# Sixteen graphs through a four-layer stack: who issues Q's first copies, where the third exponential stands, who writes the result's second half, and where V is computed in graph one

## The edit

Five parts. (1) Q's first copies: before graph one ScalarE issues nine of twelve, at each later boundary six of twelve. (2) The exponential of unit 2 stands ahead of unit 0's pT copy on ScalarE, and the row-sum pass (`dropped`) one turn later. (3) Rows 4 to 7 of the result go from GpSimd to ScalarE (4, 5) and VectorE (6, 7), in turn 2 of the next graph's attention. (4) In graph one alone, V is computed and copied ahead of the first scores, and two units' scores instead of four stand ahead of the loop. (5) The wait for W1 and W2 in split form moves from the prologue to the first product with W1.

```diff
+        def V_LATE(b):
+            return b > 0
@@ SyncE
-                    stack_q(b + 1, 1 - v, 0)
+                    stack_q(b + 1, 1 - v, 0, (0, 1))
...
-            stack_q(0, 0, 0)
+            stack_q(0, 0, 0, (G - 1,))
@@ GpSimd
-            def normalise_y(b):
-                pool.wait_ge(y_shift[1].sem, y_shift[1].at(b, 2))
-                for t in range(TPH, NT):
-                    nc.gpsimd.tensor_scalar(y_out[1][:, t - TPH, :], res[:, t, :], rstd[:, 0, t:t + 1],
-                                            neg_mean[:, 0, t:t + 1], ALU.mult, ALU.add).then_inc(y_done[1].sem, 1)
...
-                    if n == 5 and b > 0:
-                        normalise_y(b - 1)
@@ ScalarE, attention
                     if n == 0:
-                        if b == 0:
+                        if not V_LATE(b):
                             act.wait_ge(k_stacked.sem, k_stacked.at(0, NH * STACK))
+                            project_v(b, 2)
                         project_v(b, 0)
-                    if 1 <= n <= UNITS:
-                        u = n - 1
+                    def exponential(u):
...
+                    if 1 <= n <= UNITS and n != LAG + 1:
+                        exponential(n - 1)
                     if n == LAG:
-                        project_v(b, 2)
+                        if V_LATE(b):
+                            project_v(b, 2)
+                        exponential(LAG)
+                        if b > 0:
+                            normalise_y(b - 1, (4, 5))
...
-                    if n % TPH == 2 and n < UNITS:
+                    if n % TPH == 3 and n < UNITS:
@@ ScalarE, behind the last activation with W1
+                if has_next:
+                    act.wait_ge(k_stacked.sem, k_stacked.at(b + 1, NH * STACK))
+                    for r in (2, 3):
+                        for part, src in enumerate((q_hi[1 - v], q_hi[1 - v], q_lo[1 - v])):
+                            act.dma_start(qs[1 - v][HD * part:HD * (part + 1), 0, r::G, :].bitcast(F32),
+                                          src[HD * r:HD * (r + 1), :, 0:2 * P].bitcast(F32))\
+                                .then_inc(q_stacked[0].sem, 16)
@@ ScalarE, prologue
+            act.wait_ge(qk_lo.sem, qk_lo.at(0, 8))
+            for r in range(G - 1):
+                for part, src in enumerate((q_hi[0], q_hi[0], q_lo[0])):
+                    act.dma_start(...)   # as above, buffer 0
@@ VectorE
+            def normalise_y(b, ts):
+                dve.wait_ge(rstd_done[3][0].sem, rstd_done[3][0].at(b, 2))
+                for t in ts:
+                    nc.vector.tensor_scalar(y_out[1][:, t - TPH, :], res[:, t, :], mv[:, t, 0:1], rstd[:, 0, t:t + 1],
+                                            ALU.subtract, ALU.mult).then_inc(y_done[1].sem, 1)
...
+                if not V_LATE(b):
+                    project_v(b, 3)
+                    project_v(b, 1)
...
-                    if n in (1, LAG + 1):
+                    if V_LATE(b) and n in (1, LAG + 1):
                         project_v(b, 1 if n == 1 else 3)
+                    if n == LAG and b > 0:
+                        normalise_y(b - 1, (6, 7))
@@ TensorE
-                for n in range(NP):
+                first = NP if V_LATE(b) else LAG
+                for n in range(first):
                     unit_scores(n)
-                    project_v(b, n)
+                    if V_LATE(b):
+                        project_v(b, n)
                 for n in range(LAG, TURNS):
-                    if NP <= n < UNITS:
+                    if first <= n < UNITS:
                         unit_scores(n)
...
+                    if b == 0 and k == 0:
+                        pe.wait_ge(w12_lo_done, 2)
...
             pe.wait_ge(qk_lo.sem, qk_lo.at(0, 8))
+            for i in range(NP):
+                project_v(0, i)
             pe.wait_ge(consts, CONSTS)
             pe.wait_ge(weights_in, 16 * WEIGHT_DMAS)
-            pe.wait_ge(w12_lo_done, 2)
```

More of the change, by code:

```diff
@@ L878, in _ @@
                                      scale=q_scale[:, k // 2:k // 2 + 1]).then_inc(qk_hi.sem, 1)
+            act.wait_ge(qk_lo.sem, qk_lo.at(0, 8))
+            for r in range(G - 1):
+                for part, src in enumerate((q_hi[0], q_hi[0], q_lo[0])):
+                    act.dma_start(qs[0][HD * part:HD * (part + 1), 0, r::G, :].bitcast(F32),
+                                  src[HD * r:HD * (r + 1), :, 0:2 * P].bitcast(F32)).then_inc(q_stacked[0].sem, 16)
             act.wait_ge(weights_in, 16 * WEIGHT_DMAS)
@@ L1163, in batch @@
                 if not has_next:
[L1164 to L1167, removed]
+                    normalise_y(b, (6, 7))
             dve.wait_ge(wqk_hi_done, 1)
@@ L1280, in product_o @@
                     last.then_inc(y0_ps.sem, 1)
-                for n in range(NP):
+                first = NP if V_LATE(b) else LAG
+                for n in range(first):
                     unit_scores(n)
-                    project_v(b, n)
+                    if V_LATE(b):
+                        project_v(b, n)
                 for n in range(LAG, TURNS):
-                    if NP <= n < UNITS:
+                    if first <= n < UNITS:
                         unit_scores(n)
                     if n == LAG:
-                        pe.wait_ge(v_act.sem, v_act.at(b, 1))
-                        pe.wait_ge(v_dve.sem, v_dve.at(b, 1))
-                    if n == LAG + 1:
+                        pe.wait_ge(v_act.sem, v_act.at(b, 1 if V_LATE(b) else 2))
+                        pe.wait_ge(v_dve.sem, v_dve.at(b, 1 if V_LATE(b) else 2))
+                    if V_LATE(b) and n == LAG + 1:
                         pe.wait_ge(v_act.sem, v_act.at(b, 2))
-                    if n == AV_LAG:
+                    if V_LATE(b) and n == AV_LAG:
                         pe.wait_ge(v_dve.sem, v_dve.at(b, 2))
```

## The computation

```python
def layer0(x, adj):                 # x [16,1024,256], adj [16,1024,1024]
    q, k, v = heads(x @ W_q.T), heads(x @ W_k.T), heads(x @ W_v.T)   # 8 heads of 32
    s = q @ k.T / sqrt(32) + adj * W_e          # W_e: one number per head
    s = where(adj != 0, s, -inf)
    return merge(softmax(s) @ v) @ W_o.T
x = layernorm(x + layer0(x, adj))
x = layernorm(x + softplus(xn @ W_self + (I - s_out*adj*s_in) @ xn @ W_neigh))  # xn = norm(x)*gamma+beta
x = layernorm(x + (x + relu(adj @ h @ W_rel + b_rel + h @ W_root)))             # h = norm(x)*gamma+beta
x = layernorm(x + (relu(((1 + eps) * x + adj @ x) @ W1 + b1) @ W2 + b2))
```

## Baseline

| | before |
|---|---|
| median of 3 runs | 4633.41 us |
| profiled execution | 4633.51 us |
| span of its profile | 4631.7 us |
| TensorE matmul (PE) busy | 4548.6 us, 98% |
| VectorE (DVE) busy | 3417.2 us, 74% |
| ScalarE (ACT) busy | 2870.7 us, 62% |
| GpSimd (POOL) busy | 2591.3 us, 56% |
| mean granted clock of TensorE | 0.996 |

### One profiled run, no edit

One profiled execution on the slowest core, in us unless ns is written; L12 is line 12 of the kernel. 1 busy time (PEld: TensorE's weight loads), 2 busy tenths in 40 slices (PEclk: granted clock), 3 DMA queues, 4 the chain that ended last, 5 costly groups with the idle time before them and its releaser, 6 DMA issues.

```text
span 4631.7 us, 109967 instructions
## 1 busy us (share of the span) xinstructions
PE 4548.6 (98%) x43776; PEld 3832.7 (83%) x43776; DVE 3417.2 (74%) x6647; ACT 2870.7 (62%) x5895; POOL 2591.3 (56%) x2533
## 2 busy tenths in 40 slices
PE   7999999999999999999999999999999999999998
PEld 5888888888888888888888888888788887988887
DVE  6859677596876958769597695966859678596784
ACT  6739467394773837648386483855838558394682
POOL 6548275482844728447294572935629366392652
PEclk8999999999999999999999999999999999999999
DMA  5132041320413204132141321314213042230410
GB/s 161 58 91 88 10 140 49 92 88 10 142 47 101 79 16 141 42 101 81 27 133 38 109 80 39 118 33 117 72 47 115 29 121 68 54 112 24 126 54 10
DMA packets 199981, 354.47 MB, mean 77 GB/s; under 512 B 26416, under 2 KB 127536, under 8 KB 199472
## 3 DMA queue, kind: packets, MB, share of 16 engines
q1 hardware_dynamic: 199472, 347.45, 24.4%
HBM read 104.08 MB, written 16.78 MB: 26 GB/s over the span
## 4 chain that ended last, share of the span: by engine, by line
PE 89%; DVE 5%; SPq 2%; ACT 1%; POOL 1%; issue 1%; DMA 1%; DVEq 0%; ACTq 0%; POOLq 0%
PE psum L1332 21%; PE psum L1309 11%; PE psum L1204 10%; PE psum L1268 10%; PE psum L1205 10%; PE psum L1206 10%; PE psum L1371 5%; PE psum L1277 2%; PE psum L1232 2%; PE psum L1254 2%; PE psum L1395 2%; PE psum L1212 1%; PE psum L1412 1%; PE psum L1317 1%; SPq L407 1%
## 5 line engine op out<-in xcount | busy, mean ns | idle before, releaser
L970 DVE CUSTOM_DVE_ANT_0 row<-psum,row,we_neg 128x1024 f32<-128x1024 f32 x1024 | 1304.7, 1275 | 66.1 <-POOL row L599 40.5
L734 ACT ACTIVATE row<-row,neg_max 128x1024 f32<-128x1024 f32 x1024 | 1174.7, 1147 | 23.0 <-DVE neg_max L970 22.3
L1332 PE MATMUL psum<-ident,row 128*128 128x128 f32 x8192 | 1092.0, 277 | 18.2 <-ACT row L734 18.1
L1332 PEld LDWEIGHTS psum<-ident,row 128*128 128x128 f32 x8192 | 911.3, 140 | 206.6 <-issue 95.2
L599 POOL COPY row<-adj_sided 128x1024 f32 x784 | 795.6, 1040 | 151.1 <-PE psum L1332 143.2
L991 DVE COPY pT<-psum 128x512 f32<-128x512 f32 x1024 | 703.9, 687 | 110.9 <-PE psum L1332 110.2
L1268 PE MATMUL psum<-ks,qs 96*128 96x512 f32 x2048 | 730.5, 438 | 23.8 <-DMA qs<-q_lo 21.4
L749 ACT ACTIVATE pT<-psum 128x512 f32<-128x512 f32 x1024 | 599.9, 586 | 130.8 <-PE psum L1332 130.8
L1204 PE MATMUL psum<-z_lo,adjT_hi 128*128 128x256 f32 x2048 | 596.0, 291 | 0.0
L509 POOL TENSOR_SCALAR var_e<-mv 128x4 f32<-128x4 f32 x192 | 44.2, 230 | 958.0 <-DVE mv L943 951.4
L1206 PE MATMUL psum<-z_hi,adjT_lo 128*128 128x256 f32 x2048 | 579.7, 283 | 0.0
(11 more groups left out here) (155 smaller groups left out, 8137.7 us busy)
## 6 DMA issues: line engine op xcount, KB each, us to landing
row<-adj_sided SPq DMA_DIRECT2D x240, 512.0 KB, 3.0
adj_n<-in_adj_dram SPq DMA_DIRECT2D x64, 1024.0 KB, 7.3
x<-in_x_dram SPq DMA_DIRECT2D x32, 1024.0 KB, 6.0
ks<-k_hi SPq DMA_DIRECT2D x256, 128.0 KB, 2.6
qs<-q_hi SPq DMA_DIRECT2D x512, 64.0 KB, 2.5
ks<-k_lo SPq DMA_DIRECT2D x128, 128.0 KB, 2.6
qs<-q_lo SPq DMA_DIRECT2D x256, 64.0 KB, 2.1
out_dram<-y_out SPq DMA_DIRECT2D x32, 512.0 KB, 4.4
```

The costliest lines, as they stand in the source:

```text
L734: nc.scalar.activation(row[:, u % ROW_SLOTS, :], row[:, u % ROW_SLOTS, :], ACT.Exp, scale=-1.0, bias=neg_max[:, u:u + 1], accum_out=row_su ...
L970: nc.vector.tensor_tensor_reduce(row[:, n % ROW_SLOTS, :], score_pair(n), row[:, n % ROW_SLOTS, :], we_neg[:, n % H:n % H + 1], 3e38, ALU. ...
L1332: last = nc.tensor.transpose(pT_bank(k)[:, i * P:(i + 1) * P], row[:, u % ROW_SLOTS, j * P:(j + 1) * P], ident)
```

## Forecast, written ahead of the run

The prediction took TensorE to bound the kernel, busy 4548.6 of 4631.7 us. It summed 11 us at the start and 9 us in the other 15 graphs to 20 us, so 4613 us, range 4604 to 4624.

## Timing with the edit

New time over old: 0.9966, so close to no change.

The changed kernel took 4620.74 us, the median of 7 runs (4618.06 to 4622.17), against 4635.24 us (4633.41 to 4638.75) for the kernel before, timed anew beside it: 14.5 us less, ratio 0.9966, interval 0.9956 to 0.9976. The profiled executions are 12.1 us apart (spans of 4631.7 and 4619.6 us).

What follows compares the result with a forecast made beforehand.

Steps and rivals of the forecast that it cites:

- Start: Start of graph one: earlier Q copies and V's products moved into TensorE's wait, 13.7 us together, less 2.7: 11 us.
- 5 us for earlier Q copies: Before graph one: with nine copies moved to ScalarE, the last Q copy lands at about 41.7 instead of 46.7 us.
- 8.5 us for V's products: Graph one: V's four products (3.27 and three of about 1.73 us) move into TensorE's wait for Q.
- exposed chains of the first units: Graph one: TensorE waits for the first units' maximum and exponential, part at the lower granted clock; 2.7 us taken off.
- Other 15 graphs: Graphs two to sixteen: earlier third exponential and earlier GpSimd give 0.6 us per graph that TensorE keeps, 9 us.
- the 0.6 us forecast: GpSimd, without its 2.18 us of result rows, starts its step behind V's last product only 0.6 us earlier.
- Boundaries between graphs: At each later boundary ScalarE has room for the six Q issues; no gain entered in the sum.
- The forecast's strongest way to a slower kernel: ScalarE's result rows delay its first pT copy, net about 1 us in 15 graphs; its issues eat the start's gain: 4640 us.

## Review

### Why the prediction was right about the direction and over a third too high in the gain

The kernel became faster by 14.5 us; 20 us were forecast. The main cause is the start of the launch: in the profiled pair graph two starts 9.3 us earlier (325.2 instead of 334.5 us), mostly because V of graph one is computed while TensorE waits for Q. With V alone put back between the scores, graph two started 6.4 us later, graph three 4.9 us later, and the kernel took 4625.94 us instead of 4620.74; with the first Q copies of graph one alone given back to SyncE, graph two started 3.0 us later and the kernel took 4624.02 us. The second cause is GpSimd's relief: with rows 4 to 7 of the result alone given back to it, the kernel took 4627.41 us and each graph 286.1 us instead of 285.6.

- **Start, forecast 11 us, came 9.3.** The mechanism was right: V's four products fit into the wait for Q. The forecast added 5 us for earlier Q copies and 8.5 us for V's products and took 2.7 us off for the exposed chains of the first units. (It wrote 13.7 us for the first two, which make 13.5.) The step that missed here is the 5 us: the first scores came only 3.5 us earlier. It took SyncE's issues at 0.60 us each. With ScalarE issuing at the same time they took up to 1.03 us, and the last K issue ended near 39.8 us; with SyncE as the only issuer it ended at 37.4 us. The 2.7 us held in size: from its first scores to graph two's, graph one became 5.8 us shorter, 8.5 less 2.7. But two effects hide in it. After TensorE's idle wait (6.0 us, before 18.1) the granted clock was at 0.50, the 1.2 GHz level, and stayed there for 6.9 us behind the first scores (43.3 to 50.2 us), where it had been 4.2 us (46.8 to 51.0 us). Against that, GpSimd's next step, which waits for V's last product, began at 46.62 us instead of 57.99 us, and the wait for unit 12 (0.54 us before) is gone in graph one, which the forecast didn't name. The Trainium skill, in "DMA: Bandwidth & Descriptors", section "Issuing engines are not separate DMA queues", says that copies started by different engines run on the same 16 DMA engines and interleave, and that issuing on several saves only the issuing time. The trace agrees as far as the first scores go: nine issues of 0.60 us moved, and less than their issuing time was saved.
- **Other 15 graphs, forecast 9 us: the step that failed.** It held that TensorE keeps 0.6 us per graph from the earlier exponential and the earlier GpSimd. A graph became 0.2 us shorter, 3 us in all. The first product with exponentials and V does start 0.7 us earlier, but GpSimd copies the adjacency rows for units 8 and 12 when its own chain gets there, and TensorE waits for maximum and exponential behind them. With the old order of the exponential and the old place of the row-sum pass put back, the kernel took 4617.58 us, a graph 285.4 us: nothing was lost. With GpSimd's last preparation step for block 1 cut by 1.66 us, a graph fell by 1.6 us to 284.0 and the kernel to 4596.62 us. So what is won ahead of unit 8 is lost at units 8 and 12 unless GpSimd is earlier too. GpSimd was earlier: its step behind V starts 9.05 us after the first scores instead of 9.59, close to the 0.6 us forecast. But of these 0.5 us 0.4 arrived at unit 12 (31.68 instead of 32.07 us), and about half of that went at the end of the attention. There TensorE waits 0.19 us in each graph for unit 63's exponential, for the row-sum pass, moved by one turn, now stands right ahead of it. The timeline of ScalarE in the changed kernel, graph eleven:

```profile
3027.39 0.57 ACT L752 ACTIVATE pT<-psum 128x512 f32<-128x512 f32 x1
3027.87 0.62 ACT L762 ACTIVATE dropped<-adj_n 128x512 bf16<-128x512 f32 x1
3028.39 0.19 ACT L762 ACTIVATION_READ_ACCUMULATOR dropped<-adj_n 128x1 f32 x1
3028.49 1.14 ACT L730 ACTIVATE row<-row,neg_max 128x1024 f32<-128x1024 f32 x1
```

In the kernel with the old order that pass stands one exponential earlier and the wait isn't there. Four kernels show the two parts side by side, by the median time of graphs three to fifteen:

| | exponential and pass as before | both moved |
|---|---|---|
| result rows 4 to 7 by GpSimd | 285.80 us (the kernel before) | 286.06 us |
| by ScalarE and VectorE | 285.44 us | 285.61 us (the changed kernel) |

Taking the result rows from GpSimd saves 0.36 to 0.45 us per graph, and moving the exponential and the pass costs 0.17 to 0.26 us. That the pass is the costly one of the two edits is read from the timeline; neither was undone alone, nor was it tried which of them brings the 0.49 us wait at unit 8 when GpSimd keeps the result rows.

- **Boundaries between graphs, priced at nothing.** TensorE's waits for Q there fell from 3.4 us in four graphs to 1.0 us in one, and in three of five other profiles with ScalarE's issues there were none. With these issues alone given back to SyncE there were 5.4 us in five graphs and the kernel took 4623.43 us. The intervals overlap, so that this part helps is likely and not shown. Part of such a wait comes back by itself: in the kernel before, graph four, which began 2.3 us late, took 285.3 us instead of 285.8. GpSimd had caught up: its step behind V started 9.1 us after the first scores instead of 9.6, and unit 12 was transposed at 31.6 us instead of 32.1.
- **The forecast's strongest way to a slower kernel**, ScalarE's two result rows delaying its first pT copy, didn't happen: that copy starts 9.43 us after the first scores, right behind the result rows, and started at 9.44 us before. But unit 3's exponential now stands behind that copy, a second one and the row-sum pass, and unit 3's transposes, which start at 12.7 us, come 0.3 us later behind their scores than unit 2's. That is less than the 0.62 us saved at unit 2.
- **The last graph took 1.3 us more** in this profile. TensorE is idle for 8.62 us there in both kernels, and behind it the granted clock is at 0.50, the 1.2 GHz level. Before, the 2.8 us from 4577.6 us on had 0.50 and the 3 us from 4580.5 us had 1.00; after, the 3 us from 4564.0 us had 0.50 and the next 3 us 0.57, so the low level lasted longer. Other profiles show that this is scatter: with the changed kernel's code for the last graph it took 294.2 us with V of graph one put back and 292.7 us with the first Q copies of graph one given back to SyncE, as against 292.9 us before and 294.2 us after. The Trainium skill, in "TensorE: Matmul & The Clock Gate", section "Part 1: The HAM clock gate (the "warmup" mystery)", says that how many matmuls run slow at the start of a kernel varies between runs of that kernel; these profiles show the same scatter behind an idle stretch. It may be one reason why profiled pairs differ by 12.1 us and medians by 14.5.
- **The moved wait for W1 and W2** wasn't undone alone. VectorE's split of W2 ends at 43.66 us and the first scores start at 43.32 us, so by this trace the old wait would have held them up by some 0.3 us.

The undone parts, as differences from the changed kernel's median: 5.2 (V), 3.3 (first Q), 6.7 (result rows), -3.2 (exponential and pass) and 2.7 us (later Q) make 14.7 us, against the 14.5 measured. Counted against the kernel before as it ran beside each, the same five are 5.4, 4.9, 6.8, -3.0 and 4.4 us and make 18.5. The interval of each ratio reaches 4 to 7 us to either side, and those of the five all overlap that of the changed kernel, that of the result rows barely. No single time with V or the result rows put back lies among the changed kernel's, though. So neither sum is a proof, and what the single parts do is shown by the times inside the traces rather than by the medians.

### What to carry to other kernels

When an engine's wait is to be shortened, look one step further for the engine whose chain sets the next wait: a gain that is ahead of that gate is given back at it. A time inside a graph that doesn't move when work before it does (here unit 12, at 31.67 and 31.68 us) shows that there is such a gate, and a kernel with a shorter step in the suspected chain shows which: with 1.66 us less on GpSimd, each graph was 1.6 us shorter. Independent work put into a long wait at the start of a launch was the largest gain here. Sharing copies between two issuing engines gained less than the issues moved, because each engine's issues became slower (SyncE's up to 1.03 us instead of 0.60).

### What the runs showed that was not expected

- The waits that the profile prints understate a gate. Near unit 12 they are 0.19 and 0.54 us, and taking 1.66 us from GpSimd's chain gave 1.6 us per graph. 1.2 of it came between units 11 and 12, where the start-to-start time fell from 2.50 to 1.34 us, and 0.3 at unit 8, whose transposes took 1.14 us in the chain of waits instead of 0.88 and show no wait at all. Start-to-start times are the better measure there.
- With SyncE and ScalarE issuing together, most issues took 0.76 to 1.03 us on SyncE where nearly all take 0.60 alone, and ScalarE's nine took 7.6 us.
- Computing V ahead of graph one's first scores released GpSimd as well: its next step began at 46.62 us, and at 54.89 us with V alone put back.
- GpSimd's 2.2 us of result rows cost 0.4 to 0.5 us per graph and not 2.2, since its next step waited for V's last product for 1.7 us once they were gone.
